# Two layer norms ahead of the first mixture: the second statistic computed from the first

## The chip, the cores and the metric

The kernel runs on one core of one Trainium2 chip. The metric is the device time of one execution in microseconds, and of several executions the median.

## The reference

A batch of 64 images of 224x224x3 goes through a small vision transformer (4 layers, width 128, 8 heads), a class token is put in front, and the 198 tokens of each image pass four residual stages: a decayed softmax attention ("retention"), a mixture of eight experts with GELU, a linear attention, and a mixture of eight experts with ReLU. The part that the change touches is the input of the first mixture. It is normalized twice: once by the plain norm of the residual stage, and once more by the norm of the mixture itself.

```python
def layer_norm(x, g, b):                       # inside the first mixture, EPS = 1e-05
    m = x.mean(-1, keepdims=True)
    v = ((x - m) ** 2).mean(-1, keepdims=True)
    return (x - m) / jnp.sqrt(v + EPS) * g + b

def _L0_ffn_ref(x, ...):
    xn = layer_norm(x, ln_g, ln_b)
    ...                                        # gates and experts read xn
    return layer_norm(x + combined, out_g, out_b)

h = h + _L0_attn_ref(_layernorm(h, axis=-1), ...)
h = h + _L0_ffn_ref(_layernorm(h, axis=-1), ...)      # x of the mixture is a norm of h
h = h + _L1_attn_ref(_layernorm(h, axis=-1), ...)
h = h + _L1_ffn_ref(_layernorm(h, axis=-1), ...)
```

If v is the variance of h and EPS the small constant, the first norm divides by sqrt(v + EPS). The variance of its result is exactly v / (v + EPS), and the second norm divides by the root of that plus EPS.

## The kernel before

**Layout.** Activations lie with the 128 features on the partitions and the tokens in the free dimension. Two images (396 columns) form one unit of work of a group, and there are two groups, A and B, with buffers, PSUM banks and semaphores of their own (hA and hB, zA and zB, psA and psB). A group goes through the whole network with its two images in one round. A loop of 2 iterations holds 8 rounds each, so there are 16 rounds of both groups. Everything is float32; a matmul of 128x128 by 128x396 shows up as two records.

**Order.** `stream` lists the operations of one group with what each of them follows. `merged` puts the lists of both groups into one order by a planner: it knows a latency and a step for each operation (`TIMES`, the first two numbers) and a favour (the third), takes the operation that can start first, and lets another operation of the same engine go ahead if it could start within `YIELD` steps of that and has the higher favour. `AHEAD` is a handicap of group A, and `LOAD_COUNTS` says which share of a table load of ScalarE counts in the start that is compared. Each engine then carries out its operations strictly in that order, with waits on semaphores. Nothing is decided at run time.

**Tables.** ScalarE needs one table for exp and ln ("log"), one for the exact GELU of the transformer, and one for the tanh GELU of the first mixture. Where the order of ScalarE changes from one to another, a table is loaded (L1004 for log, ahead of the function for the others). Square, copy and ReLU are in every table.

**The two norms.** `centered` (kind `ln_full`) is: a matmul with the centering matrix into PSUM bank 1 (L791), two reads of it by ScalarE, one that copies it to `G.u` and one that squares it to `G.sq` (L1016, L1017), a matmul of the squares with the averaging matrix into bank 0 (L787, which is the variance in every row), ln and exp on it in place (L1022, L1024), and a product on VectorE (L1149), `G.z = G.u * rstd`. `G.u` and `G.sq` are slots of the tile called work. `normalized` (kind `ln_z`) follows ahead of the first mixture: a square of `G.z` on ScalarE (L1013), the averaging matmul again (L787), ln and exp (L1022, L1024), and the product `G.u = G.z * rstd` (L1149). Gates (L956) and experts (up L965, activation L1104, down L980) of the first mixture read `G.u`; `G.z` is needed after it, for the sum that `moe0_out` normalizes.

**Around it.** In the mixture TensorE runs `up` (L965) two blocks ahead of `down` (L980), and ScalarE's activation (L1104) stands between them. VectorE picks the experts from the gates (L1232 to L1265), their weights are turned by TensorE (L971), read by ScalarE (L1109), written to memory by a DMA of SyncE (L1357) and read back, spread over all partitions (L1363), before VectorE may weight an expert's result (L1273, L1278). The images of the next round are loaded by SyncE (L544) at the beginning of the second mixture.

Of the kernel before, what the change touches and what calls it, by code (L numbers as in the profile page):

```python
# [16 lines left out]
ALU = mybir.AluOpType  # L17
# [69 lines left out]
class Group:  # L87
# [10 lines left out]
    "attn": {"av": (0.88, 0.81, -5544.2), "exp": (0.498, 0.381, 715.6), "o_sum": (0.373, 0.271, 488.5),  # L98
        "o_read": (0.336, 0.216, -4641.1), "o_scale": (0.358, 0.272, -2081.2), "proj": (0.602, 0.429,
        4592.7), "proj_add": (0.415, 0.331, 5490.5), "rsum": (0.771, 0.696, 7735.2), "st": (0.612,  # L100
        0.543, -8252.1)},
    "conv": {"conv": (2.817, 2.653, -6586.2), "zero": (0.127, 0.077, -785.7), "conv_h": (0.363, 0.303,
        -1153.1)},
    "linear": {"av": (0.88, 0.81, 5375.3), "decay": (1.039, 0.963, -1402.1), "floor": (0.57, 0.486, -5899.6),
        "k_scale": (0.57, 0.488, -5325.7), "norm": (0.831, 0.665, 3631), "o_read": (0.501, 0.401,
        3995.1), "proj": (0.854, 0.69, -3106.6), "proj_add": (0.567, 0.507, -4281), "q_scale": (0.56,
        0.5, -6718.4), "qk": (0.829, 0.665, -4484.7), "qk_square": (0.501, 0.381, -1300.2), "rnorm":
        (1.19, 1.097, -1865.2), "st": (0.712, 0.742, 4941.4), "v": (1.037, 0.873, -6639.3), "v_read":
        (0.597, 0.497, -896.4)},
    "ln_full": {"center": (0.905, 0.665, -4134.6), "center_read": (0.891, 0.778, -8123.3), "rstd": (1.081,  # L110
        1.111, 2265.3), "scale": (0.566, 0.484, -1534.8), "stat": (0.829, 0.665, 7573.7)},
    "ln_h": {"rstd": (0.751, 0.667, -1965.3), "scale": (0.36, 0.277, -1342.9), "square": (0.367, 0.259,
        -906.2), "stat": (0.602, 0.432, 12499.8)},
    "ln_z": {"rstd": (1.082, 0.994, -13202), "scale": (0.566, 0.506, 653.6), "square": (0.523, 0.423, 14640),
        "stat": (0.829, 0.665, -4669)},
    "mlp": {"fc1": (0.5, 0.402, -1774), "fc2": (0.499, 0.338, 4208.6), "fc2_add": (0.42, 0.333, -16567),
        "gelu": (0.584, 0.489, 14337.6)},
    "moe": {"acc": (0.571, 0.488, 239.2), "ct_read": (0.49, 0.381, -6004.6), "down": (0.828, 0.665,
        -23873.4), "gap_exp": (0.206, 0.112, 5886.2), "gate": (0.806, 0.662, 6625), "gateT": (0.505,
        0.341, -9173.1), "gates": (1.9, 1.85, 10094.3), "hid_relu": (0.591, 0.474, 1378.8), "hid_tanh":  # L120
        (0.591, 0.489, -2384.6), "rows_out": (3.9, 0.5, 4000.2), "cb_load": (4.4, 0.5, -1008.6),
        "x_load": (12.5, 2.52, 4630.5), "columns": (2.86, 2.8, 1865.4), "term": (0.629, 0.538, -2174.8),
        "top": (1.349, 1.379, -7192.5), "up": (0.828, 0.665, -6635.6)},
    "moe0_out": {"affine": (0.705, 0.608, 7146.5), "out_add": (0.571, 0.511, 5749.9), "rstd": (1.082, 1.112,
        4061.3), "scale": (0.566, 0.506, 4589.3), "square": (0.532, 0.432, 12770.3), "stat": (0.933,
        0.769, -416.8), "sum_z": (0.57, 0.51, 6979.5)},
    "moe1_out": {"out_add": (0.57, 0.51, -17031.4), "out_read": (0.597, 0.497, -9707.8), "out_turn": (0.68,
        0.517, 4826)},
    "qkv": {"k_low": (0.627, 0.539, -16694.5), "k_read": (0.679, 0.564, -7187.2), "max": (0.968, 0.886,
        -5554.7), "max_parts": (0.569, 0.401, -8024.3), "max_rows": (0.527, 0.364, 1619.1), "q_mask":  # L130
        (0.67, 0.566, 571.1), "q_shift": (0.62, 0.537, -7515.6), "q_both": (0.629, 0.569, 4795.4), "qk":
        (0.829, 0.665, 2067), "smax": (0.427, 0.356, 4611.7), "k_fix": (0.679, 0.659, -2274.9), "v":
        (1.037, 0.967, 2422.8), "v_read": (0.636, 0.477, -6185)},
    "retention": {"av": (1.507, 1.345, -6699.3), "exp": (0.742, 0.642, -4301.2), "max": (0.56, 0.487, -14847.3),
        "max_parts": (0.389, 0.329, -1198.6), "o_scale": (1.166, 1.094, 7284.4), "probsum": (1.505,
        1.343, 5939), "q_read": (0.492, 0.381, -9318.5), "q_round": (0.367, 0.307, -6764.8), "qk":
        (0.829, 0.665, -19035.3), "rsum": (1.018, 0.918, -13405.1), "smax": (0.51, 0.35, -15084.1),
        "st": (1.463, 1.3, -1461.7), "v": (1.036, 0.873, -8104.5), "v_read": (0.597, 0.494, -3001)},
    "tower_out": {"tower_out": (0.682, 0.622, -6983.1)},
# [246 lines left out]
YIELD = 0.226  # L386
# [1061 lines left out]
```

## Time and profile before

| | us |
|---|---|
| median of 3 runs | 6913.05 (6911.37 to 6920.68) |
| the profiled execution | 6908.62 |
| its span, from the first to the last instruction | 6906.9 |
| TensorE busy | 6117.7 (89%) |
| ScalarE busy | 4816.9 (70%) |
| VectorE busy | 3604.3 (52%) |
| mean granted clock of TensorE | 0.987 of full speed |

Busy time is the time in which an engine carried out at least one instruction; the span of TensorE that is not busy, some 790 us, is time in which it waited. The 16 rounds follow each other about every 423.4 us, and one interval, across the two iterations of the loop, is 452.1 us.

### The profile page before, as it was taken

To read this page: it belongs to the slowest core of one execution; us is meant where nothing else is said; L and a number is where in the kernel's file an instruction comes from. 1 tells how busy PE (TensorE), PEld (TensorE's weight loads), DVE (VectorE), ACT (ScalarE), POOL (GpSimd) and SP (SyncE) were. 2 spreads that over 40 slices of the span, in tenths; PEclk is the share of its full clock that TensorE was granted. 3 is DMA by queue.
4 is the path that set the end of the run, shared out by engine and by line. 5 is a ranking of instruction groups with operands and counts; after the bars stand their busy time and mean duration, and the time that the engine had idled before them with its cause. 6 is when DMAs were issued, how large, how long until landed. Compare 5 with 4: busy or idle time off the path is not lost. (4 is left out here: it accounts for less than half of the span.)

```text
span 6906.9 us, 113635 instructions
## 1 busy us (share of the span) xinstructions
PE 6117.7 (89%) x41316; PEld 3916.4 (57%) x41316; DVE 3604.3 (52%) x8540; ACT 4816.9 (70%) x10026; POOL 549.2 (8%) x622
## 2 busy tenths in 40 slices
PE   7898988989889898898978989889898998989888
PEld 5555555555555555555555555555655555555554
DVE  5546355463654636456355463645636456364553
ACT  3857768587685866758658586675867758677685
POOL 1000010010101001010010100101001010010100
PEclk8999999999999999999989999999999999999999
DMA  4030030301203021030210302103030030300303
GB/s 95 6 61 4 22 47 8 60 3 33 36 15 54 1 40 29 17 52 1 50 19 15 54 1 40 29 18 51 1 52 17 20 49 1 62 7 20 49 7 62
DMA packets 190284, 209.12 MB, mean 30 GB/s; under 512 B 16692, under 2 KB 188352, under 8 KB 189088
## 3 DMA queue, kind: packets, MB, share of 16 engines
q1 hardware_dynamic: 176704, 195.26, 15.9%
q10 hardware_dynamic: 13024, 6.49, 0.4%
q8 instruction: 343, 5.62, 0.3%
q14 instruction: 213, 1.74, 0.1%
HBM read 194.39 MB, written 7.30 MB: 29 GB/s over the span
## 5 line engine op out<-in xcount | busy, mean ns | idle before, releaser
L1104 ACT ACTIVATE workA<-psA,vec 128x396 f32<-128x396 f32 x768 | 445.6, 590 | 542.3 <-PE psA L965 539.1
L1104 ACT ACTIVATE workB<-psB,vec 128x396 f32<-128x396 f32 x768 | 444.8, 590 | 433.5 <-PE psB L965 428.2
L980 PE MATMUL psA<-workA,w 128*128 128x396 f32 x1536 | 644.3, 507 | 11.0 <-DVE q_bfA L1273 11.0
L980 PE MATMUL psB<-workB,w 128*128 128x396 f32 x1536 | 640.2, 506 | 0.0
L1055 ACT ACTIVATE workB<-psB 99x396 f32<-99x396 f32 x1024 | 459.1, 507 | 93.0 <-PE psB L846 83.5
L1171 DVE TENSOR_REDUCE negmB<-psB 99x4 f32<-99x788 f32 x512 | 486.6, 970 | 17.3 <-PE psB L821 17.2
L1171 DVE TENSOR_REDUCE negmA<-psA 99x4 f32<-99x788 f32 x512 | 489.7, 970 | 11.1 <-PE psA L821 11.1
L1055 ACT ACTIVATE workA<-psA 99x396 f32<-99x396 f32 x1024 | 457.8, 504 | 31.2 <-PE psA L846 30.7
L965 PE MATMUL psA<-workA,w 128*128 128x396 f32 x1024 | 431.3, 506 | 15.2 <-ACT workA L1104 14.2
L965 PE MATMUL psB<-workB,w 128*128 128x396 f32 x1024 | 426.6, 501 | 18.7 <-ACT workB L1104 18.7
L980 PEld LDWEIGHTS psB<-workB,w 128*128 128x128 f32 x1536 | 287.1, 191 | 208.2 <-issue 11.6
L980 PEld LDWEIGHTS psA<-workA,w 128*128 128x128 f32 x1536 | 280.7, 190 | 203.1 <-issue 18.5
L846 PE MATMUL psA<-q_partsA,keysA 64*99 64x198 f32 x4096 | 310.9, 269 | 83.6 <-ACT workA L1055 79.2
L1004 ACT ACT_TABLE_LOAD x290 | 372.1, 1283 | 5.1
L846 PE MATMUL psB<-q_partsB,keysB 64*99 64x198 f32 x4096 | 314.8, 272 | 51.1 <-ACT workB L1055 42.1
L846 PEld LDWEIGHTS psA<-q_partsA,keysA 64*99 64x99 f32 x4096 | 230.5, 162 | 197.5 <-issue 169.6
L846 PEld LDWEIGHTS psB<-q_partsB,keysB 64*99 64x99 f32 x4096 | 232.9, 164 | 168.1 <-issue 132.1
L821 PE MATMUL psB<-keysB,q_partsB 64*99 64x198 f32 x2048 | 217.9, 287 | 88.4 <-DVE negmB L1171 39.9
L965 PEld LDWEIGHTS psB<-workB,w 128*128 128x128 f32 x1024 | 189.4, 190 | 166.7 <-ACT workB L1104 39.0
L821 PE MATMUL psA<-keysA,q_partsA 64*99 64x198 f32 x2048 | 217.8, 287 | 74.1 <-DVE negmA L1171 42.1
L1013 ACT ACTIVATE workB<-hB 128x198 f32<-128x198 f32 x288 | 100.0, 368 | 257.6 <-DVE hB L1141 142.3
L787 PE MATMUL psB<-workB,meanm 128*128 128x198 f32 (+1 forms) x768 | 241.0, 409 | 41.8 <-ACT workB L1013 37.6
(363 smaller groups left out, 12587.7 us busy)
## 6 DMA issues: line engine op xcount, KB each, us to landing
arenaA<-in_x SPq DMA_DIRECT2D x204, 189.0 KB, 10.1
arenaB<-in_x SPq DMA_DIRECT2D x204, 189.0 KB, 9.9
qB<-gate_rows SPq DMA_DIRECT2D x128, 198.0 KB, 3.1
gate_rowsB<-gate_rows SPq DMA_DIRECT2D x128, 198.0 KB, 3.8
qA<-gate_rows SPq DMA_DIRECT2D x128, 198.0 KB, 3.5
gate_rowsA<-gate_rows SPq DMA_DIRECT2D x128, 198.0 KB, 3.5
w<-in_m_w SPq DMA_DIRECT2D x2, 2048.0 KB, 13.9
out<-workB ACTq DMA_DIRECT2D x16, 198.0 KB
```

What stands on the lines that cost most here:

```text
L787: pe.matmul(o, meanm[:, :], G.sq[:, cols], start=True, stop=True)\
L821: mm = pe.matmul(G.ps[0:TT, 2 * par + half, qt * TOK:(qt + 1) * TOK], G.q_parts[r, grp, b * TOK + qt * TT:b * TOK + (qt + 1) * TT], G.k_hi ...
L846: mm = pe.matmul(G.ps[0:TT, (2 * i + half) % 3, kt * TOK:(kt + 1) * TOK], keys[r, 2 * grp + par, keys_of], G.q_parts[r, 2 * part + grp, b ...
L965: pe.matmul(bank(G, i % 2), w1[n][:, i, :], src[:, :], start=True, stop=True)\
L980: pe.matmul(bank(G, 2 + e % 2), w2[n][:, i, :], G.hid[:, i % 4, :], start=(f == 0), stop=(f == ft - 1)).then_inc(S["down"], 1)
L1004: act.preload_act_table_set("natural_log_exp_and_others")
L1013: act.activation(G.sq[:, cols], (G.h if kind == "ln_h" else G.z)[:, cols], ACT.Square).then_inc(S["sq"], 1)
L1055: act.activation(G.ring[0:TT, i % RING, :], G.ps[0:TT, i % 3, 0:2 * TOK], ACT.Exp, scale=HD ** -0.5).then_inc(S["exp"], 1)
L1104: act.activation(G.hid[:, i % 4, :], bank(G, i % 2), ACT.Gelu_apprx_tanh if n == 0 else ACT.Relu, bias=v("m0_b1" if n == 0 else "m1_b1", i ...
L1171: dve.tensor_reduce(G.negm[:, h0:h0 + 3:2, b, :], src, X, ALU.max, negate=True).then_inc(S["max"], 1)
```

## The change

The kinds `ln_full` and `ln_z` ahead of the first mixture become one, `ln_two`. Centering, its two reads and the averaging matmul stay. From the variance ScalarE makes its inverse (ln, then exp with scale -1, `var_inverse`) and, from the same ln, the first factor (exp with scale -0.5, `rstd_once`). VectorE multiplies variance and inverse (`var_ratio`), which is the variance of the first norm's result, and ScalarE makes the second factor of it (ln and exp, `rstd_twice`). VectorE applies the factors one after the other (`scale_once`, `scale_twice`). The table of times and favours, and three constants of the planner, have new values, so the order of all engines is a new one everywhere.

```diff
 TIMES = {
-    "attn": {"av": (0.88, 0.81, -5544.2), "exp": (0.498, 0.381, 715.6), "o_sum": (0.373, 0.271, 488.5),
...
-    "ln_z": {"rstd": (1.082, 0.994, -13202), "scale": (0.566, 0.506, 653.6), "square": (0.523, 0.423, 14640),
-        "stat": (0.829, 0.665, -4669)},
...
+    "attn": {"av": (0.88, 0.81, -7744.9), "exp": (0.497, 0.381, 542.3), "o_sum": (0.373, 0.271, 1125.9),
...
+    "ln_two": {"center": (0.828, 0.665, -5719.8), "center_read": (0.891, 0.776, -6874.2), "stat": (0.828,
+        0.665, 8517.8), "var_inverse": (1.081, 0.993, -748.5), "var_ratio": (0.566, 0.484, -2733.3),
+        "rstd_once": (0.5, 0.38, 1662.9), "scale_once": (0.566, 0.484, -2605.8), "rstd_twice": (1.081,
+        0.994, -15662.9), "scale_twice": (0.556, 0.474, 347.9)},
...
+def normalized_twice(add, after):
+
+    stat = add("pe", "stat", 0, add("act", "center_read", 0, add("pe", "center", 0, after)))
+    inverse = add("act", "var_inverse", 0, stat)
+    ratio = add("dve", "var_ratio", 0, inverse)
+    once = add("dve", "scale_once", 0, add("act", "rstd_once", 0, inverse))
+    return add("dve", "scale_twice", 0, add("act", "rstd_twice", 0, ratio), once)
...
-        step("ln_full", 1, rnd, lambda add: centered(add, last))
-        step("ln_z", 0, rnd, lambda add: normalized(add, last))
+        step("ln_two", 0, rnd, lambda add: normalized_twice(add, last))
...
-YIELD = 0.226
-AHEAD = -14.8
-LOAD_COUNTS = 0
+YIELD = 0.118
+AHEAD = -14.2
+LOAD_COUNTS = 0.414
...
+                        elif op == "var_inverse":
+                            act.wait_ge(S["stat_psum"], at["stat_psum"] + 1)
+                            act.activation(bank(G, 1), bank(G, 0), ACT.Ln, bias=eps[:, 0:1]).then_inc(S["log"], 1)
+                            act.wait_ge(S["log"], at["log"] + 1)
+                            act.activation(G.sq, bank(G, 1), ACT.Exp, scale=-1.0).then_inc(S["var_inverse"], 1)
+                        elif op == "rstd_once":
+                            act.wait_ge(S["var_inverse"], at["var_inverse"] + 1)
+                            act.activation(bank(G, 1), bank(G, 1), ACT.Exp, scale=-0.5).then_inc(S["rstd"], 1)
+                        elif op == "rstd_twice":
+                            act.wait_ge(S["ratio"], at["ratio"] + 1)
+                            act.activation(bank(G, 0), G.sq, ACT.Ln, bias=eps[:, 0:1]).then_inc(S["log"], 1)
+                            act.wait_ge(S["log"], at["log"] + 2)
+                            act.activation(bank(G, 0), bank(G, 0), ACT.Exp, scale=-0.5).then_inc(S["rstd"], 1)
...
+                        elif op == "var_ratio":
+                            dve.wait_ge(S["var_inverse"], at["var_inverse"] + 1)
+                            dve.tensor_tensor(G.sq, bank(G, 0), G.sq, ALU.mult).then_inc(S["ratio"], 1)
+                        elif op == "scale_once":
+                            dve.wait_ge(S["rstd"], at["rstd"] + 1)
+                            dve.tensor_tensor(G.z[:, :], G.u, bank(G, 1), ALU.mult).then_inc(S["z"], 1)
+                        elif op == "scale_twice":
+                            dve.wait_ge(S["rstd"], at["rstd"] + 2)
+                            dve.wait_ge(S["z"], at["z"] + 1)
+                            dve.tensor_tensor(G.u, G.z[:, :], bank(G, 0), ALU.mult).then_inc(S["z"], 1)
```

## Rows read from the trace of the kernel before

**Rows 1.** The page: busy time, share of the span and instructions of each engine.
```profile
PE 6117.7 (89%) x41316; PEld 3916.4 (57%) x41316; DVE 3604.3 (52%) x8540; ACT 4816.9 (70%) x10026; POOL 549.2 (8%) x622
```

**Rows 2.** Windows of one round: us, busy us (and instructions) of PE, PEld, DVE, ACT, POOL, then clock, DMA.
```profile
976.60:1168.60 192.00, 164.17 (x1580) 114.49 (x1579) 124.11 (x277) 160.15 (x375) 15.96 (x24) 1.00 0.01 1
...
745.00:791.00 46.00, 41.49 (x178) 25.50 (x179) 16.67 (x71) 39.75 (x68) 0.00 (x0) 1.00 0.12 32
...
818.00:863.00 45.00, 43.09 (x183) 23.76 (x182) 16.46 (x30) 29.17 (x47) 0.00 (x0) 1.00 0.12 23
...
880.00:900.00 20.00, 14.57 (x76) 7.88 (x76) 9.18 (x18) 6.44 (x13) 5.67 (x2) 0.83 0.19 62
```

**Rows 3.** Timeline (start us, us, engine, line), group B's two norms, group A one stage behind.
```profile
748.53 0.56 ACT L1022 ACTIVATE psB<-psB,eps 128x396 f32<-128x396 f32 x1
...
749.12 0.48 ACT L1024 ACTIVATE psB<-psB 128x396 f32<-128x396 f32 x1
...
749.65 0.56 DVE L1149 TENSOR_TENSOR zB<-workB,psB 128x396 f32<-128x396 f32 x1
...
750.32 0.53 ACT L1013 ACTIVATE workB<-zB 128x396 f32<-128x396 f32 x1 [0.72 <-DVE zB L1149]
750.76 0.50 ACT L1016 ACTIVATE workA<-psA 128x396 f32<-128x396 f32 x1
...
751.16 0.49 ACT L1017 ACTIVATE workA<-psA 128x396 f32<-128x396 f32 x1
...
752.87 0.56 ACT L1022 ACTIVATE psA<-psA,eps 128x396 f32<-128x396 f32 x1
...
753.61 0.86 PE L956 MATMUL psB<-wg,workB 128*99 128x8 f32 x8 [0.97 <-DVE workB L1149]
...
755.75 1.49 PE L795 MATMUL psA<-zA,wret 128*128 128x396 f32 x4
```

**Rows 4.** Windows, as rows 2, of the same place in two of the 16 rounds.
```profile
748.29:753.59 5.30, 2.67 (x7) 0.89 (x6) 2.11 (x6) 4.26 (x10) 0.00 (x0) 1.00 0.00 0
...
6281.67:6286.97 5.30, 2.66 (x7) 0.89 (x6) 2.11 (x6) 4.26 (x10) 0.00 (x0) 1.00 0.00 0
```

**Rows 5.** Timeline, group A's two norms beside group B's first mixture.
```profile
774.71 1.28 ACT L1004 ACT_TABLE_LOAD   x1
...
776.00 0.56 ACT L1022 ACTIVATE psA<-psA,eps 128x396 f32<-128x396 f32 x1
...
777.23 0.83 PE L980 MATMUL psB<-workB,w 128*128 128x396 f32 x2
777.43 0.57 DVE L1278 TENSOR_TENSOR q_bfB<-q_bfB,workB 128x396 f32<-128x396 f32 x1
...
778.40 0.59 ACT L1104 ACTIVATE workB<-psB,vec 128x396 f32<-128x396 f32 x1
...
779.04 0.93 PE L965 MATMUL psB<-workB,w 128*128 128x396 f32 x2 [0.99 <-ACT workB L1104]
779.81 0.83 PE L787 MATMUL psA<-workA,meanm 128*128 128x396 f32 x2
780.48 0.83 PE L980 MATMUL psB<-workB,w 128*128 128x396 f32 x2
780.62 1.28 ACT L1004 ACT_TABLE_LOAD   x1
...
783.80 0.79 PE L956 MATMUL psA<-wg,workA 128*99 128x8 f32 x8
```

**Rows 6.** Timeline of SyncE's queue, in group B's second mixture.
```profile
872.99 0.29 SPq L1357 DMA_DIRECT2D gate_rows<-ctB  x1
...
881.29 0.83 SPq L1363 DMA_DIRECT2D qB<-gate_rows  x2
```

**Rows 7.** Groups of instructions with shapes: count, busy us, mean ns, idle before and releaser.
```profile
L1104 ACT ACT_TABLE_LOAD x160 | 205.3, 1283 | 2.8
...
L787 PE MATMUL psB<-workB,meanm 128*128 128x396 f32 x192 | 86.2, 531 | 6.8 <-ACT workB L1017 3.9 <-ACT workB L1013 2.9
```

More of the change, by code:

```diff
@@ L97 @@
 TIMES = {
-    "attn": {"av": (0.88, 0.81, -5544.2), "exp": (0.498, 0.381, 715.6), "o_sum": (0.373, 0.271, 488.5),
[L99 to L109, printed above, removed]
@@ L116 @@
[L116 to L123, printed above, removed]
@@ L124 @@
[L124 to L138, printed above, removed]
@@ L139 @@
-    "tower_out": {"tower_out": (0.682, 0.622, -6983.1)},
+    "attn": {"av": (0.88, 0.81, -7744.9), "exp": (0.497, 0.381, 542.3), "o_sum": (0.373, 0.271, 1125.9),
+        "o_read": (0.336, 0.216, -2758.5), "o_scale": (0.357, 0.272, 364.2), "proj": (0.602, 0.429,
+        4609.1), "proj_add": (0.415, 0.331, 2856.1), "rsum": (0.771, 0.696, 10088.5), "st": (0.613,
+        0.542, -6614.4)},
+    "conv": {"conv": (2.817, 2.654, -5736.1), "zero": (0.127, 0.077, -1827.8), "conv_h": (0.362, 0.302,
+        -526.8)},
@@ new lines @@
+    "linear": {"av": (0.88, 0.81, 7920), "decay": (1.04, 0.964, -3742.4), "floor": (0.571, 0.486, -5081.6),
+        "k_scale": (0.57, 0.487, -2488.7), "norm": (0.831, 0.665, 2096.8), "o_read": (0.501, 0.401,
+        3275.9), "proj": (0.853, 0.69, -5595.6), "proj_add": (0.56, 0.5, -4123.4), "q_scale": (0.56,
+        0.5, -8632.8), "qk": (0.829, 0.665, -2655.3), "qk_square": (0.501, 0.381, 1506.1), "rnorm":
+        (1.189, 1.097, -1812.1), "st": (0.915, 0.743, 7663.7), "v": (1.037, 0.873, -8732.8), "v_read":
+        (0.597, 0.497, 398.7)},
@@ new lines @@
+    "mlp": {"fc1": (0.5, 0.402, 313.4), "fc2": (0.499, 0.338, 3261.4), "fc2_add": (0.42, 0.333, -16773.4),
+        "gelu": (0.585, 0.489, 14262.2)},
+    "moe": {"acc": (0.571, 0.489, -794), "ct_read": (0.474, 0.381, -9202.9), "down": (0.828, 0.665,
+        -22811.6), "gap_exp": (0.206, 0.112, 6148), "gate": (0.807, 0.662, 5305.6), "gateT": (0.505,
+        0.341, -8158.4), "gates": (1.9, 1.85, 9855.8), "hid_relu": (0.591, 0.474, 738.9), "hid_tanh":
+        (0.591, 0.489, -1553.3), "rows_out": (3.9, 0.5, 3032.2), "cb_load": (4.4, 0.5, -2410.1),
+        "x_load": (12.5, 2.52, 3355.5), "columns": (2.86, 2.8, 3486.3), "term": (0.629, 0.538, -770.5),
+        "top": (1.352, 1.382, -6946.5), "up": (0.828, 0.665, -8480.4)},
@@ new lines @@
+    "retention": {"av": (1.507, 1.345, -6736.2), "exp": (0.742, 0.642, -2474.7), "max": (0.561, 0.487, -12222.2),
+        "max_parts": (0.389, 0.329, 285.7), "o_scale": (1.165, 1.094, 8611.1), "probsum": (1.504, 1.343,
+        7060.2), "q_read": (0.483, 0.381, -7695.7), "q_round": (0.367, 0.307, -3578.5), "qk": (0.829,
+        0.665, -16148.8), "rsum": (1.018, 0.918, -12549), "smax": (0.51, 0.35, -11425.8), "st": (1.463,
+        1.3, 2365.6), "v": (1.036, 0.872, -9162.8), "v_read": (0.571, 0.494, -298.6)},
@@ L140 @@
+    "tower_out": {"tower_out": (0.684, 0.624, -9382.1)},
 }
@@ L310, in signals @@
         "ln_h": by_image,
-        "ln_z": ln,
+        "ln_two": {"cen_psum": 1, "cen": 1, "sq": 1, "stat_psum": 1, "log": 2, "var_inverse": 1, "ratio": 1, "rstd": 2, "z": 2},
         "ln_full": ln | {"cen_psum": 1, "cen": 1},
@@ L373, in stream @@
     return ops, sorted(at)
-TABLES = {"rstd": "log", "exp": "log", "rsum": "log", "rnorm": "log", "gap_exp": "log", "gelu": "gelu", "hid_tanh": "tanh"}
+TABLES = {"rstd": "log", "var_inverse": "log", "rstd_once": "log", "rstd_twice": "log", "exp": "log", "rsum": "log", "rnorm": "log", "gap_exp": "log", "gelu": "gelu", "hid_tanh": "tanh"}
 HANDOVER = {("act", "pe"): 0.1, ("dve", "pe"): 0.1, ("act", "dve"): 0.035, ("dve", "act"): 0.035, ("pe", "act"):
```

22 lines of the change are left out of this document (15 added, 7 removed).

## The prediction

> **What bounds the kernel now.** I read the page first: TensorE is busy for 89% of the span, ScalarE for 70%, VectorE for 52% [rows 1]. TensorE is what is nearest to full, so a matmul that goes is worth its time wherever TensorE is never idle, and nothing where it waits anyway. Which of the two holds has to be read stage by stage, so I cut one round into windows [rows 2]. The long one, 192 us of transformer layers, has TensorE at 164.2 and ScalarE at 160.2: neither is full, and 28 us of TensorE's idle time in each round lies there, between operations of two groups that wait for each other. The stage of the change, 46 us, has TensorE at 41.5 (4.5 idle) and ScalarE at 39.8. The stretch of the first mixture behind it is almost full (43.1 of 45). A last window, of 20 us, stands out: TensorE is busy for only 14.6 us, and its granted clock has a mean of 0.83. The third view is the timeline of the two places at which the two norms stand, since the groups are at different stages there: B does its norms while A is in short serial steps too [rows 3], and A does its norms while B is in its first mixture [rows 5]. The rounds are alike to a few hundredths of a microsecond [rows 4], so what is read in one counts 16 times, and one microsecond per round is 16 us, or 0.23%.
>
> **What goes and what comes.** Per group and round the change removes one square (0.53 us on ScalarE, L1013 in rows 3), one averaging matmul on TensorE (two records), and its wait. Its records are the first to look for in the new trace [rows 7]. It adds one exp on ScalarE (0.48, by L1024 in rows 3) and one product on VectorE (0.56, by L1149). Ln and exp of the second factor stay. ScalarE's own work is thus unchanged to 0.05 us, VectorE gets 32 x 0.56 = 18 us more and has the room at 52%. The matmul holds TensorE for the distance to the next one behind it, 780.48 - 779.81 = 0.67 us [rows 5]. If all 32 counted in full, that is 21.4 us.
>
> **The chain of B.** Before, from the first ln to the gate's matmul: 753.61 - 748.53 = 5.08 us [rows 3]. After: exp ends at 749.60 as now; the product is then done when L1149 is done now, at 750.21; ln follows at 750.25, exp 0.59 later (the distance of the two in rows 3), to 751.32; the product of 0.57 ends at 751.94, and the gate starts at 752.0. The extra exp starts 0.40 after the one before it (the distance from L1016 to L1017, two reads that don't depend on each other) and is over at 750.0, before the new ln wants ScalarE, so it costs nothing here; if that cover went, it would cost its 0.4. The gate comes 1.6 us earlier. But A's centering reads stand at 750.76 on ScalarE. They would now wait for B's exp until 751.3, 0.57 later. Before, A's ln at 752.87 stood behind B's, so a part of that was already paid; I work it out as 0.4 later for A. TensorE, freed of B's matmul, runs gate and two ups of B (about 0.7 and 2 x 0.67) from 752.0 to 754.0, and then has nothing until A's projections, which come at 755.75 before and some 0.4 later now. Nearly the whole gain of B can be lost in this hole. So B is worth between 0 and 1.6 us per round; I take the middle, 0.8, since the new order may let A's reads go first, and B's activations come a microsecond earlier in any case.
>
> **The chain of A.** Here TensorE works for B until its backlog ends at 777.23 + 0.67 = 777.9 and is idle to 779.04, some 1.1 us, as ScalarE is busy with tables: the log table from 774.71, ln and exp, then the tanh table, first activation at 778.40 [rows 5]. A second pair of loads follows for the second norm from 780.62; no idle time of TensorE comes of it. After, ln and exp, the extra exp and the second ln and exp stand close together, with a gap of some 0.6 us for the product on VectorE, partly filled by the extra exp. So one pair of loads, 2 x 1.28 = 2.57 us of ScalarE per round and 41 us in all, should go, but ScalarE isn't the bound here. In exchange it stays longer at the log table: 776.00 + 1.07 + 0.57 + 0.04 + 1.07 = 778.75, and 1.28 for the load gives an activation at 780.1 in place of 778.40, later still if the product queues behind B's weighting on VectorE. TensorE would stand from 777.9 until A's gate, which now comes at 779.5 to 779.7 in place of 783.80: 1.7 idle for 1.1, less the matmul of 0.67: about zero. If the order puts activations of B in between, the matmul's 0.67 is the gain. I take 0.3 per round.
>
> A rule of the Trainium skill can be weighed against these rows. In rows 5 the function behind a table load starts 1.29 us after the load does (774.71 to 776.00), so a switch costs 1.28 us and nothing more. The page "ScalarE: Activation LUTs", section "What ACT_TABLE_LOAD costs", puts a drain of about 1.38 us on top, some 2.66 us for each switch. By that, as an estimate from that page, the pair that goes would be worth 5.3 us of ScalarE per round in place of 2.57. The trace doesn't agree, and neither figure enters the sum.
>
> **What is moved.** A's gate is 4.1 us earlier and B's 1.6, so A is 2.5 us further ahead of B. Behind this TensorE is full for 40 us, and there a chain that is ready earlier saves nothing by itself. The lead counts first in the window from 880 to 900, where A's linear attention is a chain of short steps and B's second mixture should cover it, but waits for its gate weights: written at 872.99, read back from 881.29, behind the loads of the next images in the DMA queues [rows 6]. TensorE is 5.4 us idle there, and its clock, 1.00 in the windows ahead, has a mean of 0.83 [rows 2]: at the half clock for a third of the window. A lead of A lets more of its chain run while B still has two experts' work. The price of the whole stall is 5.4 us and about 3 us of clock; the shift moves it by between 0 and 2.5 us; nearest are the 0 of rows 2's full stretches, and I take 0.5.
>
> **The new order.** New favours, half the `YIELD` and a `LOAD_COUNTS` of 0.414 reorder every engine in every stage. Counting a load as 0.414 x 1.28 = 0.53 us makes ScalarE stay with a table if other work is due within that time. In rows 5 the works of one table stand further apart than that, so I expect no further loads to go. In the transformer's 192 us the 28 us of idle time can shrink or grow. The trace has no row for another order. Bounds: 1.5 us per round either way, a twentieth of that idle time; I take zero.
>
> **Sum.** 0.8 + 0.3 + 0.5 = 1.6, with the digits kept 1.65 us per round, x 16 = 26 us. The profiled execution took 6908.6 us (span 6906.9 and 1.7 around it): 6882. The median of the runs shown is 4.4 above it, so by that it would be 6887; I name 6884.
>
> **Rivals.**
> (1) Hidden: both holes, the one before A's projections and the one before A's gate, take everything, and only rounding is left: 6895 to 6922. For it speaks that TensorE waits in both places already [rows 3, 5]; against it, that B's activations come earlier and the stretch behind is full.
> (2) Slower, by the log table: ScalarE serves B's first mixture only after both factors of A. It decides once the first activation comes over 0.67 us later than now (the matmul pays for that much) and A's gate doesn't fill the hole. With the product behind B's weighting and sum on VectorE [rows 5] it ends at 778.5, ln and exp at 779.6, the load at 780.9, and the first up follows the activation by 0.64: 781.5. TensorE waits 3.6 instead of 1.1, less 0.67: +1.8 per round, and B's norms give nothing: +29, 6938.
> (3) The order helps: A's lead and the new favours close half of the stall of 880 to 900, 4.2 us per round with its clock: -67, 6842. For it speaks that this stall is regular and only a few us wide, against it that the loads of images still go ahead of the gate weights.
> (4) The order hurts: the transformer's stretch or that stall grows by 2 to 4 us per round, 6945 to 6975.
> (5) The change doesn't do what it says: if the second factor were computed with a table pair of its own, rows 5's pattern of two visits remains, and only the matmuls count, where TensorE is full: 16 x 0.67 = 11, 6900. That falls at the edge of (1).
> The clock rule of the skill is beside (3). The window of 880 to 900 shows 0.83 behind 5.4 us of idle time, and the full stretches 1.00. "TensorE: Matmul & The Clock Gate", section "HAM oscillation — how this bites in real kernels", tells of a kernel whose waits for DMAs make the clock fall again and again; the trace agrees. By it a hole that is closed gives back more than its width, and a new one costs more.
>
> **How the numbers follow.** Forecast (gain of 14 to 50) 0.45; helped by the order 0.14; hidden 0.22; slower by the table 0.12; hurt by the order 0.07. What this kernel's measurement tells from no change is about 0.2%, 13.8 us. Faster 0.59, same 0.22, slower 0.19. The range leaves out the lower half of the helped case and most of the last one: 6825 to 6940. The cases that are faster hold most of the chance, and their likeliest range is 6863 to 6899.
>
> **What would show it.** Averaging matmuls of 396 columns: 160 records in each group instead of 192. Table loads for tanh: 144 instead of 160, one fewer per round, and as many fewer for log [rows 7]. B's chain from the first ln to the gate: 3.5 us instead of 5.1. A's gate within 5 us of its first ln. TensorE's idle time in the stage of the change 4.5 us or less per round where it was 4.5; if more, rival (2). The window of A's linear attention at the same idle time and clock, otherwise (3) or (4). The prediction is wrong if the 192 us of transformer layers change by more than 1.5 us; then the order, not the norms, made the time.

## The result: slower by 1.7%, with fewer instructions

| | before | after |
|---|---|---|
| median, us | 6912.21 (4 runs, 6902.99 to 6920.68) | 7024.31 (4 runs, 7017.72 to 7038.10) |
| ratio to before | | 1.0170, 95% interval 1.0156 to 1.0184 |
| span of the profiled execution, us | 6906.9 | 7036.5 |
| mean granted clock of TensorE | 0.987 | 0.969 |

Forecast was 6884 us in a range of 6825 to 6940. The time lies 84 us above the range.

The page after, with the line of rows 1:

```profile
span 7036.5 us, 113507 instructions
PE 6198.9 (88%) x41252; PEld 3976.5 (57%) x41252; DVE 3628.7 (52%) x8572; ACT 4786.2 (68%) x9994; POOL 543.1 (8%) x622
```

The reader should stop at TensorE here. It has 64 records fewer than before (41252 for 41316, the 32 matmuls of two records) and is busy for 81 us *more*. Fewer instructions that are busy for longer have become slower one by one, and the column that can tell why is the clock. I cut the trace into rounds, from B's gate of the first mixture (L956 before, L966 after) to the next, in windows whose columns are those of rows 2. One round before, then a usual and the fastest one after:

```profile
2446.88:2870.24 423.36, 378.79 (x2572) 241.17 (x2572) 223.21 (x530) 300.53 (x627) 33.32 (x38) 0.99 0.16 28
```

```profile
4240.85:4674.37 433.52, 386.16 (x2569) 246.84 (x2569) 225.00 (x532) 298.77 (x625) 32.88 (x38) 0.97 0.16 28
2917.99:3345.00 427.01, 378.57 (x2568) 241.84 (x2568) 224.61 (x532) 298.71 (x625) 32.88 (x38) 0.99 0.16 28
```

Two rounds of one kernel with the same instructions in the same order are 6.5 us apart (433.52 and 427.01), and TensorE's busy time differs by 7.6 us. What differs in the windows is the clock, 0.97 and 0.99. (The kernel before has such differences too, 422.7 to 425.6 us.) So three amounts can be booked for every kernel, each a mean over the 14 rounds that do not cross the loop's turn: the length; TensorE's idle time (length less busy); and the clock's loss, that is (1 - granted clock) x length, from the unrounded clock of the trace. The granted clock is at one of two levels, 2.4 GHz (1.00) or 1.2 (0.50).

| per round, us | length | idle | clock's loss |
|---|---|---|---|
| before | 423.51 | 44.59 | 3.17 |
| after | 432.10 | 47.75 | 11.70 |
| difference | +8.59 | +3.16 | +8.53 |

The three don't add up exactly, since idle time within a slow stretch is booked in both columns, and since the matmuls that went are in neither (2 x 0.67 = 1.33 us). 14 x 8.59 = 120 us, with 10 at the turn of the loop (462.3 for 452.1) and about -1 ahead of the first gate and behind the last, are the 129.6 us between the spans. By this account the clock is the larger part of the loss, new idle time the smaller. A microsecond of clock's loss need not be a whole microsecond of time, though: a slower TensorE can also fill holes in which it would have waited.

**Where the clock falls.** The timeline of TensorE after, at B's norms (rows 3 show the same place before):

```profile
1182.06 0.93 PE L801 MATMUL psB<-hB,center 128*128 128x396 f32 x2 [1.31 <-DVE hB L1258]
1182.83 0.91 PE L797 MATMUL psA<-workA,meanm 128*128 128x198 f32 x4
1183.97 0.93 PE L797 MATMUL psB<-workB,meanm 128*128 128x396 f32 x2 [0.24 <-ACT workB L1025]
1186.40 1.17 PE L801 MATMUL psA<-hA,center 128*128 128x396 f32 x2 [1.49 <-DVE hA L1247]
1188.64 1.50 PE L966 MATMUL psB<-wg,workB 128*99 128x8 f32 x8 [1.07 <-DVE workB L1173]
1189.99 1.67 PE L797 MATMUL psA<-workA,meanm 128*128 128x396 f32 x2
1191.45 2.66 PE L975 MATMUL psB<-workB,w 128*128 128x396 f32 x4
1193.95 1.49 PE L805 MATMUL psA<-zA,wret 128*128 128x396 f32 x4
```

B's gate takes 1.50 us where it took 0.86 [rows 3], and the averaging matmul behind it 1.67 where one is 0.93 at full clock. The holes before the gate are the ones of the kernel before; what is gone is the matmul that stood in the last of them. The ten microseconds ahead of B's gate and the ten behind it, first before and then after:

```profile
743.61:753.61 10.00, 5.79 (x18) 2.31 (x16) 4.21 (x10) 7.30 (x19) 0.00 (x0) 1.00 0.00 0
753.61:763.61 10.00, 10.00 (x57) 6.97 (x58) 5.42 (x30) 6.73 (x13) 0.00 (x0) 1.00 0.12 37
```

```profile
1178.64:1188.64 10.00, 5.88 (x24) 3.30 (x22) 4.75 (x11) 8.10 (x18) 0.00 (x0) 0.92 0.00 1
1188.64:1198.64 10.00, 10.00 (x43) 6.96 (x44) 4.87 (x28) 5.99 (x12) 0.00 (x0) 0.74 0.01 3
...
1418.64:1428.64 10.00, 9.79 (x38) 7.17 (x38) 6.84 (x11) 4.27 (x9) 0.00 (x0) 0.52 0.01 2
```

TensorE is busy for 5.8 of 10 us ahead of the gate in both kernels, and only after the change the clock is at 0.74 behind it, when TensorE is full and each lost clock costs time. The last row is a second place, 230 us behind the gate in the transformer layers: TensorE is busy all through, at 0.52. By places, the mean loss per round after is 2.4 us around B's gate (from 10 us ahead of it to 10 behind; before: 0.0), 1.6 in the next 50 us, most of it behind A's gate (0.0), 2.2 in A's linear attention, 130 to 150 us behind B's gate (2.6), and 3.7 from 220 to 250 us behind it (0.5). The other 1.8 us lie elsewhere behind 180 us.

**The steps of the chains**, group A's norms after (ScalarE and TensorE; rows 5 before):

```profile
1211.51 1.28 ACT L1014 ACT_TABLE_LOAD   x1
1212.81 0.56 ACT L1028 ACTIVATE psA<-psA,eps 128x396 f32<-128x396 f32 x1
1213.40 0.50 ACT L1030 ACTIVATE workA<-psA 128x396 f32<-128x396 f32 x1
1213.93 0.48 ACT L1033 ACTIVATE psA<-psA 128x396 f32<-128x396 f32 x1
1214.54 0.59 ACT L1036 ACTIVATE psA<-workA,eps 128x396 f32<-128x396 f32 x1
1215.17 0.48 ACT L1038 ACTIVATE psA<-psA 128x396 f32<-128x396 f32 x1
1215.67 1.28 ACT L1125 ACT_TABLE_LOAD   x1
1216.96 1.07 ACT L1125 ACTIVATE workB<-psB,vec 128x396 f32<-128x396 f32 x2
```

```profile
1214.03 0.83 PE L990 MATMUL psB<-workB,w 128*128 128x396 f32 x2
1216.31 0.86 PE L966 MATMUL psA<-wg,workA 128*99 128x8 f32 x8 [1.45 <-DVE workA L1173]
```

From the first ln to the gate it is 3.50 us, and B's chain is 3.50 too (ln at 1185.14, gate at 1188.64). The averaging matmuls and tables, for comparison with rows 7:

```profile
L1014 ACT ACT_TABLE_LOAD x274 | 351.5, 1283 | 4.9
L1125 ACT ACT_TABLE_LOAD x144 | 184.8, 1283 | 2.5
...
L797 PE MATMUL psB<-workB,meanm 128*128 128x396 f32 x160 | 71.3, 527 | 11.3 <-ACT workB L1025 10.9 <-ACT workB L1021 0.4
```

The instructions that were counted in advance came as counted. What was not counted made the time.

### The profile page after: what moved, and what is told of

The parts are those of the page before. It is cut to its first block and busy times, and to the rows that moved or that the text cites. A ratio compares the mean times of both kernels' runs of the same rounds, so it can differ in the third digit from the quotient of the medians.

```text
span 7036.5 us, 113507 instructions
## 1 busy us (share of the span) xinstructions
PE 6198.9 (88%) x41252; PEld 3976.5 (57%) x41252; DVE 3628.7 (52%) x8572; ACT 4786.2 (68%) x9994; POOL 543.1 (8%) x622
## 5 line engine op out<-in xcount | busy, mean ns | idle before, releaser
L990 PE MATMUL psB<-workB,w 128*128 128x396 f32 x1536 | 653.1, 513 | 28.3 <-DVE q_bfB L1304 28.3
L990 PE MATMUL psA<-workA,w 128*128 128x396 f32 x1536 | 650.6, 509 | 14.6 <-DVE q_bfA L1304 13.5
L975 PE MATMUL psA<-workA,w 128*128 128x396 f32 x1024 | 439.6, 514 | 14.5 <-ACT workA L1125 13.9
L975 PE MATMUL psB<-workB,w 128*128 128x396 f32 x1024 | 451.5, 528 | 0.2 <-ACT workB L1125 0.2
L990 PEld LDWEIGHTS psB<-workB,w 128*128 128x128 f32 x1536 | 289.2, 195 | 245.9 <-issue 51.2
L975 PEld LDWEIGHTS psB<-workB,w 128*128 128x128 f32 x1024 | 207.4, 204 | 159.9 <-issue 31.6
L797 PE MATMUL psA<-workA,meanm 128*128 128x198 f32 (+1 forms) x736 | 236.7, 418 | 46.9 <-ACT workA L1021 30.2
```

What stands on the lines that cost most here:

```text
L797: pe.matmul(o, meanm[:, :], G.sq[:, cols], start=True, stop=True)\
L975: pe.matmul(bank(G, i % 2), w1[n][:, i, :], src[:, :], start=True, stop=True)\
L990: pe.matmul(bank(G, 2 + e % 2), w2[n][:, i, :], G.hid[:, i % 4, :], start=(f == 0), stop=(f == ft - 1)).then_inc(S["down"], 1)
```

## The experiments

Two theories stood against each other at first. *Clock*: without its second matmul, the norms' stage no longer keeps TensorE's clock up. *Order*: the new order of everything else (favours and the planner's constants) makes the loss. All ratios are to runs of the kernel before that were taken beside them. Its medians went from 6906 to 6938 us from one such set to the next, so ratios are to be compared, not times, where two kernels are not of one set.

**The change in two halves**

norms_alone, an edit of the changed kernel:

```diff
-YIELD = 0.118
-AHEAD = -14.2
-LOAD_COUNTS = 0.414
+YIELD = 0.226
+AHEAD = -14.8
+LOAD_COUNTS = 0
...
```

The times and favours of all kinds of work but ln_two are those of before too.

> The new two norms, but all other entries of the planner's table and its three constants as before the change. Clock theory (without the second averaging matmul the holes of TensorE in the norms' stage grow sparse enough that the clock halves behind them, some 9 us per round): the fall of the clock behind B's gate stays, 7000 to 7040 us. Order theory (the new order of everything else makes the loss): this one has the old order, so 6885 to 6915 us, with the clock near 0.987.

Measured: 6938.53 us, ratio 1.0040 (1.0026 to 1.0054). Per round: length 425.62, idle 45.80, clock's loss 5.67. Neither theory had it: it is neither 7000 nor 6900. The fall around B's gate is there, though, 2.2 us per round (0.0 before), with the old order around it. The ten microseconds ahead of and behind one of B's gates:

```profile
2437.63:2447.63 10.00, 5.65 (x24) 3.30 (x22) 4.75 (x11) 8.10 (x18) 0.00 (x0) 1.00 0.00 0
2447.63:2457.63 10.00, 10.00 (x39) 6.58 (x40) 4.00 (x27) 6.02 (x12) 0.00 (x0) 0.66 0.00 0
```

order_alone, an edit of the kernel before:

```diff
-YIELD = 0.226
-AHEAD = -14.8
-LOAD_COUNTS = 0
+YIELD = 0.118
+AHEAD = -14.2
+LOAD_COUNTS = 0.414
...
```

The times and favours of all kinds of work but ln_z are the new ones too.

> The two norms as before the change, with the second square and averaging matmul, but the new table of times and favours and the new constants for all the rest. Clock theory: the matmul is still in the hole, so the clock stays up in the norms' stage; only the 3 us per round of idle time that the new order adds remain, about 6950 to 6960 us. Order theory: as slow as the changed kernel, 7020 us or more.

Measured: 6966.61 us, ratio 1.0090 (1.0070 to 1.0110). Idle 47.81 (+3.2 on before), clock's loss 3.54 (+0.4), length 426.73. This fits the clock theory's expectation in kind, 7 us dearer. The clock stays up at B's gate; the ten microseconds ahead of one and behind it:

```profile
2447.66:2457.66 10.00, 5.80 (x18) 2.32 (x16) 4.21 (x10) 7.30 (x19) 0.00 (x0) 1.00 0.00 0
2457.66:2467.66 10.00, 10.00 (x57) 6.97 (x58) 5.42 (x30) 6.60 (x13) 0.00 (x0) 1.00 0.10 26
```

The +0.4 of clock's loss is a balance of two changes, however. In A's linear attention the loss is 0.0 for 2.6 before, and from 180 us behind the gate on, mostly in the transformer's layers, it is 3.4 for 0.6. So the new order by itself brings 3.2 us of idle time and moves the clock's loss more than it adds to it; the norms by themselves bring 2.5 us of clock's loss and 1.2 us of idle time; and the two together bring 8.5 us of clock's loss. In length that is 2.11 + 3.22 = 5.3 us per round separately, 8.59 together. Why the two together cost 3.3 us more than their sum is not shown.

**Work that nobody uses**

The two kernels add matmuls whose result nothing reads; the rest of the computation is unchanged.

```diff
 pe.matmul(o, meanm[:, :], G.sq[:, cols], start=True, stop=True)\
     .then_inc(S["stat_psum"], 1)
+if kind == "ln_two":
+    for _ in range(1):
+        pe.matmul(bank(G, 2), center[:, :], G.h[:, :], start=True, stop=True)
```

That is filler1. filler3 has range(2) there, and two more behind the centering matmul of each group:

```diff
 pe.matmul(bank(G, 1), center[:, :], G.h[:, :], start=True, stop=True).then_inc(S["cen_psum"], 1)
+if kind == "ln_full" and n == 0:
+    for _ in range(2):
+        pe.matmul(bank(G, 3), center[:, :], G.h[:, :], start=True, stop=True)
```

> The changed kernel with one idle matmul of 128x396 (centering matrix by h, into a bank that nobody reads at that time) right behind the averaging matmul of the two norms, in both groups: work that nobody uses, in the same order. Clock theory: it puts the removed activity back and the clock behind B's gate falls less or not at all, 6960 to 7000 us. Order theory: work added to a nearly full engine, 7024 to 7045 us.

Measured: 6977.43 us, ratio 1.0104 (1.0085 to 1.0124). Adding 32 matmuls of 0.67 us, 21 us of work, took 0.7% *off* the changed kernel (1.0170). Clock's loss 5.72 for 11.70, idle 46.91, length 427.38. Of the 6.0 us of loss that went, only 0.7 lie around B's gate, where 1.7 remain; 1.6 lie behind A's gate, 1.5 in A's linear attention and 2.1 from 220 to 250 us behind B's gate. The last two places have no filler near them, so a filler also changes where the clock falls far behind it.

> The changed kernel with two such unused matmuls behind the averaging matmul of the two norms and two behind the centering matmul of the norm ahead of the retention, so that both holes ahead of B's gate (1.8 and 1.6 us) are mostly filled. Clock theory: no fall of the clock in the norms' stage, 6940 to 6980 us in spite of 64 to 128 more matmuls. Order theory: 7030 to 7080 us.

Measured: 6986.40 us, ratio 1.0110 (1.0091 to 1.0129). The loss around B's gate and in A's norms is 0.0 in each round, the total loss 4.75; the added work costs some of it again (length 428.76). It lies just above the range of the clock theory. The loss from 220 us behind the gate on is still 4.2 us, nearly as in the changed kernel (4.8). These two are the plainest evidence that the clock is a cause and not only an account: by the order theory both had to be slower than the changed kernel, and both are faster. They take back 0.6 to 0.7 of the 1.7%, with 1.3 and 5.4 us of added work per round.

**Filling holes alone**

A smaller filler, 0.2 us a piece, placed only where TensorE waits anyway. `keep` is called behind B's averaging matmul and A's centering matmul ahead of B's gate (first pair of numbers), and behind A's averaging matmul ahead of the linear attention and its second norm (second pair). Again nothing reads the results. The wait ahead of the last call is a part of the edit.

```diff
+def keep(G, times, k=3):
+    for _ in range(times):
+        pe.matmul(G.ps[:, k, NC:512], center[:, :], meanm[:, 0:512 - NC], start=True, stop=True)
...
+if kind == "ln_two" and g == 1: keep(G, 6)
+if kind == "ln_full" and n == 0 and g == 0: keep(G, 5)
+if kind == "ln_full" and n == 2 and g == 0: keep(G, 6)
...
+if i == 1 and g == 0:
+    pe.wait_ge(S["v"], at["v"] + 1)
+    keep(G, 9, 2)
```

> The kernel of norms_alone (new norms, old order) with short unused matmuls (128x116, constants, into columns of a bank that nobody uses) only in the two holes of TensorE ahead of B's gate: six behind B's averaging matmul, five behind A's centering matmul. Clock theory: the fall behind B's gate, 2.1 us per round in norms_alone, goes, some 34 us: about 6905 us. If instead the idle time and not the clock were the cost, 6938 us or more, since the holes stay as wide.

Measured: 6935.84 us, ratio 1.0025 (1.0014 to 1.0036), for 1.0040 of norms_alone. A miss, and a telling one. The fall behind B's gate is gone (the clock is 1.00 from 10 us ahead of it to 10 behind), but the loss per round is still 4.63 us: at A's linear attention it has grown from 2.6 to 3.2 us. Cut by instructions instead of windows (means over 13 rounds), the stretch from B's centering matmul to B's first projection of the linear attention takes 94.58 us before, 96.53 in norms_alone and 95.05 in keep_norms. So the fall at B's gate costs about 1.5 us of time per round, for 2.2 us of clock's loss. Of that, 1.1 us are lost again in the stretch from A's projection of the linear attention to its next gate (27.16 us for 26.03), and the round as a whole is only 0.2 us shorter (425.40 for 425.62). The windows around B's gate, and then around that place:

```profile
2428.32:2438.32 10.00, 8.08 (x46) 6.07 (x44) 4.75 (x11) 8.10 (x18) 0.00 (x0) 1.00 0.00 0
2438.32:2448.32 10.00, 9.56 (x54) 6.46 (x55) 5.36 (x30) 6.86 (x14) 0.00 (x0) 1.00 0.04 11
2568.32:2578.32 10.00, 5.12 (x33) 3.06 (x33) 3.95 (x8) 4.77 (x9) 3.04 (x2) 1.00 0.14 52
2578.32:2588.32 10.00, 10.00 (x41) 4.78 (x42) 5.66 (x11) 0.59 (x1) 0.00 (x0) 0.53 0.24 59
```

keep_norms_chain adds the second pair, 6 and 9, to that.

> As keep_norms, and in addition six such matmuls behind the averaging matmul ahead of A's linear attention and nine behind its second norm, in the hole of some 5 us that the kernel before has too. Clock theory: the second fall, 2.7 us per round, goes as well: about 6865 us, faster than both kernels. Otherwise as keep_norms or slower.

Measured: 6902.57 us, ratio 0.9967 (0.9955 to 0.9979). Clock's loss 1.71, length 423.25. Faster than both kernels as expected, by less than expected (the clock theory had 6865).

> The kernel before the change with the unused matmuls only in the hole of A's linear attention. Clock theory: its own loss there, 2.5 us per round, goes: 40 us, about 6870 us. If unused matmuls only cost: 6912 or more.

Measured: 6904.30 us, ratio 0.9974 (0.9964 to 0.9985). The old norms with the filler in the linear attention alone. Slower than the clock theory's 6870. The loss there went to 0.0, but 0.6 us per round now fall around B's gate and 1.7 (0.5 before) in the transformer's layers, 220 to 250 us behind it; in all 2.93 for 3.17. The idle time fell by 3.65 us, most of it by what the filler itself fills. The round is only 0.18 us shorter (423.33 for 423.51).

keep_after is the changed kernel, its own order left, with all four: 6, 5, 6 and 9.

> The changed kernel, its own order, with the unused matmuls in both places. Clock theory: of the 11.7 us per round lost to the half clock, the shares behind B's gate, in A's norms and in A's linear attention go, some 6 to 8 us: 6900 to 6930 us. Order theory: only the clock's share that norms_alone showed (2.5 us per round) can go: 6985 us or more.

Measured: 6987.69 us, ratio 1.0091 (1.0070 to 1.0112). By its number that is the order theory's range, 6985 or more, and a miss for the clock theory. The windows tell more. The loss around B's gate and in A's linear attention is 0.0, but 9.51 us per round remain: 8.5 us of it from 180 to 250 us behind the gate, where the changed kernel had lost 4.4. Holding the clock in two places moved most of the loss to a third. So what the new order costs can't be had back by holding the clock at the norms and in the linear attention.

keep_less is keep_norms_chain with fewer of them, 19 in a round for 26:

```diff
-keep(G, 6)
+keep(G, 4)
...
-keep(G, 5)
+keep(G, 3)
...
-keep(G, 6)
+keep(G, 3)
```

> As keep_norms_chain, with fewer unused matmuls where they are not needed to fill a hole: four and three ahead of B's gate, three and nine in A's linear attention. If the clock still holds everywhere, 6895 to 6903 us, at least as fast; if the holes are then wide enough for it to fall, 6915 us or more.

Measured: 6898.26 us, ratio 0.9943 (0.9926 to 0.9959), the fastest of all. One round, and around A's linear attention:

```profile
2434.49:2857.72 423.23, 380.97 (x2606) 244.88 (x2606) 224.23 (x532) 300.61 (x627) 33.34 (x38) 1.00 0.16 28
...
2564.49:2574.49 10.00, 7.54 (x56) 5.46 (x54) 3.91 (x8) 4.81 (x9) 4.73 (x2) 1.00 0.24 81
2574.49:2584.49 10.00, 9.90 (x67) 5.20 (x67) 6.53 (x13) 2.27 (x4) 0.00 (x0) 1.00 0.23 62
```

**Which part of the order**

Three more kernels part the constants from the times and favours. old_constants is the changed kernel with the three old constants, new_constants is norms_alone with the three new ones, and load_counts is norms_alone with one new one:

```diff
-YIELD = 0.118
-AHEAD = -14.2
-LOAD_COUNTS = 0.414
+YIELD = 0.226
+AHEAD = -14.8
+LOAD_COUNTS = 0
```

```diff
-YIELD = 0.226
-AHEAD = -14.8
-LOAD_COUNTS = 0
+YIELD = 0.118
+AHEAD = -14.2
+LOAD_COUNTS = 0.414
```

```diff
-LOAD_COUNTS = 0
+LOAD_COUNTS = 0.414
```

> The changed kernel with its new times and favours, but YIELD, AHEAD and LOAD_COUNTS as before (0.226, -14.8, 0). If the three constants make the 3 us per round of idle time that order_alone added, it comes to some 6935 to 6955 us, near norms_alone; if the favours do, it stays at 7000 us or more.

Measured: 6959.57 us, ratio 1.0034 (1.0023 to 1.0045); length 425.28, idle 45.73, loss 5.42. The time is 5 us above the expected range; by the ratio it is norms_alone again (1.0040). With the old constants the new times and favours change nothing, and the changed kernel's loss beyond norms_alone comes with the three new constants.

> The kernel of norms_alone (new norms, old times and favours) with the three new constants (0.118, -14.2, 0.414). The other half of the square: by the constants as cause 6990 us or more; by the favours 6930 to 6950 us.

Measured: 7092.37 us, ratio 1.0217 (1.0200 to 1.0234); idle 48.57, loss 8.98, and a turn of the loop of 504.7 us. As expected of the constants. With them the favours do matter: the changed kernel, with the new ones, has 1.0170.

> The kernel of norms_alone with LOAD_COUNTS alone at 0.414. If counting the table load is what costs, this has the loss of new_constants; otherwise it is within 10 us of norms_alone, 6938.

Measured: 7182.18 us, ratio 1.0345 (1.0327 to 1.0362); length 443.33, idle 52.23, loss 22.69. Neither of the two expected outcomes. One constant of the planner, on top of norms_alone (1.0040), costs 3.1%, more than the whole loss of the changed kernel.

That left the question which constant does it in the changed kernel itself. Each of three kernels sets one back:

```diff
-LOAD_COUNTS = 0.414
+LOAD_COUNTS = 0
...
-YIELD = 0.118
+YIELD = 0.226
...
-AHEAD = -14.2
+AHEAD = -14.8
```

In this order these are load_zero, yield_back and ahead_back. A fourth, yield_new, is norms_alone with YIELD = 0.118 for 0.226.

> The changed kernel with LOAD_COUNTS alone back at 0. If it is the constant that costs, ratio 1.003 to 1.006, as old_constants; if YIELD or AHEAD do, 1.012 or more.

Measured: 7067.22 us, ratio 1.0214 (1.0197 to 1.0231). Not the constant by itself. Its table loads are more than before the change [rows 7]:

```profile
L1014 ACT ACT_TABLE_LOAD x322 | 413.1, 1283 | 5.7
L1125 ACT ACT_TABLE_LOAD x192 | 246.3, 1283 | 3.4
```

> The changed kernel with YIELD alone back at 0.226. If YIELD is the cause, at most 1.008; if it is AHEAD or the three together, 1.012 or more.

Measured: 7402.11 us, ratio 1.0713 (1.0688 to 1.0738); length 457.72, idle 61.52, loss 35.52.

> The changed kernel with AHEAD alone back at -14.8. If AHEAD is the cause, at most 1.008; if YIELD or the three together, 1.012 or more.

Measured: 7015.12 us, ratio 1.0142 (1.0124 to 1.0161).

> The kernel of norms_alone (new norms, old favours, AHEAD and LOAD_COUNTS) with YIELD alone at 0.118. If YIELD is enough by itself, 1.015 or more; otherwise 1.002 to 1.008, as norms_alone.

Measured: 7105.41 us, ratio 1.0280 (1.0256 to 1.0303).

All kernels with the new norms and without fillers, side by side:

| kernel | favours | YIELD | AHEAD | LOAD_COUNTS | ratio |
|---|---|---|---|---|---|
| norms_alone | old | 0.226 | -14.8 | 0 | 1.0040 |
| old_constants | new | 0.226 | -14.8 | 0 | 1.0034 |
| the changed kernel | new | 0.118 | -14.2 | 0.414 | 1.0170 |
| new_constants | old | 0.118 | -14.2 | 0.414 | 1.0217 |
| load_counts | old | 0.226 | -14.8 | 0.414 | 1.0345 |
| yield_new | old | 0.118 | -14.8 | 0 | 1.0280 |
| load_zero | new | 0.118 | -14.2 | 0 | 1.0214 |
| yield_back | new | 0.226 | -14.2 | 0.414 | 1.0713 |
| ahead_back | new | 0.118 | -14.8 | 0.414 | 1.0142 |

So no single constant is the cause. `YIELD` or `LOAD_COUNTS` alone at its new value is enough to spoil norms_alone, and none of the three alone, set back, mends the changed kernel. With the new norms, the old three together give 1.003 to 1.004 whatever the favours; the six other settings give 1.014 to 1.071, and the changed kernel's own three, with its own favours, are among the better ones. The old three fit each other in these runs, and the order that they make is what the changed kernel gave up. Which place in the order does it was not found.

The same nine kernels settle what belongs to the norms. In each of them the clock's loss around B's gate is between 1.9 and 3.4 us per round. With the old norms it is 0.0 before, 0.2 in order_alone and 0.6 in keep_before_chain.

**Is there anything in the new norms?** The fillers make a nearly equal comparison possible, since with them the clock's loss is below 2 us per round.

keep_before is the kernel before, and keep_old_constants is old_constants, each with the fillers of keep_less (4, 3, 3 and 9).

> The kernel before the change, its own norms and order, with the unused matmuls exactly as in keep_less (four and three ahead of B's gate, three and nine in A's linear attention). keep_less had 0.994. If the new norms are worth something once the clock holds, this is slower than it, 0.997 to 0.999 by the 0.67 us of a matmul per round and group; if only the clock mattered, it is the same, 0.994.

Measured: 6902.07 us, ratio 0.9977 (0.9965 to 0.9989). By the ratio that is the first of the two outcomes; the rounds below say otherwise.

> The changed kernel with its own favours, the old constants, and the unused matmuls as in keep_less. By the clock 0.992 to 0.996, as keep_less, since old_constants and norms_alone agreed too; if the favours matter, it lies outside.

Measured: 6917.93 us, ratio 1.0004 (0.9993 to 1.0016). Outside the range, 16 us slower than keep_before, which ran beside it.

| same fillers | norms | favours | length | idle | clock's loss |
|---|---|---|---|---|---|
| keep_before | old | old | 423.08 | 41.00 | 1.95 |
| keep_less | new | old | 423.03 | 42.22 | 1.58 |
| keep_old_constants | new | new | 423.02 | 42.11 | 1.83 |

The length of a round is the same to 0.06 us. With the clock nearly held, the new norms are worth nothing per round: what the two matmuls give, TensorE waits for instead (idle 1.1 to 1.2 us more). The three ratios differ (0.9943, 0.9977, 1.0004), and in the profiles the difference lies outside these rounds. keep_old_constants has 459.8 us at the turn of the loop where keep_less has 452.3, 324.9 ahead of the first gate for 319.6, and 204.8 behind the last for 200.6. keep_before has 328.9 ahead of the first gate. Why these ends differ stays open. The intervals of keep_less and keep_before don't overlap, but their medians, 6898 and 6902, stand beside runs of the kernel before with medians of 6938 and 6919, so how much faster keep_less is as a whole stays open. Four versions beat both kernels of this case (keep_less, keep_norms_chain, keep_before_chain, keep_before), and all four have fillers in A's linear attention; the new norms without them are slower than the kernel before.

## Why the prediction was wrong, step by step

- **The counts** were right: 160 records of averaging matmuls in each group, 144 loads for tanh, 274 for log, VectorE +24 us for 18.
- **B's chain**: right, 3.50 us for the 3.5 forecast. That the hole ahead of A's projections takes the gain was seen, but half of it was still booked (0.8 us per round). Measured with the old order, norms_alone has 1.2 us more idle time per round than before for the 1.3 us of the two matmuls that went, and with the clock nearly held (keep_less and keep_before) the rounds are equal. Nearly the whole gain went into holes, as in rival (1).
- **A's chain**: right in the changed kernel: the gate 3.50 us behind the first ln, the first activation 5.45 us behind the load (1216.96 - 1211.51; forecast 780.1 - 774.71 = 5.4), TensorE idle 1.6 us ahead of the gate (forecast 1.7). The reason given for the pair of loads that goes was wrong. It was said that the second factor follows too closely for a load in between. In norms_alone and old_constants, whose LOAD_COUNTS is 0, tanh activations do go in between, the chain of A takes 7.08 us, and the loads stay at 160 and 162. At this place the pair goes by LOAD_COUNTS: in load_counts the chain is 3.50 us again, although its total of tanh loads is still 160. That the pair is worth nothing was said and is not tested by itself.
- **What is moved**: the lead of A was to give 0.5 us per round at A's linear attention. The loss of clock there is 2.2 us for 2.6, the idle time in its twenty microseconds (130 to 150 behind B's gate) 5.2 for 3.4. No gain. The new idle time comes in norms_alone too (5.2) and not in order_alone (3.4).
- **The clock** is the step that failed. It was treated as a property of one stall, of 880 to 900, and appeared in the sum and in rivals (3) and (4) only there. The stage of the change was read as TensorE idle for 4.5 us per round with a clock of 1.00 [rows 2, 4], and each step in it was priced as if it stayed at 1.00. The matmul taken out of a hole was priced at 0 to +0.67 us gained, never below zero. Around B's gate the clock's loss is 2.2 us per round with the old order (norms_alone) and 2.4 in the changed kernel, for 0.0 before; by keep_norms some 1.5 us of it are time.
- **The new order** was given zero, and 1.5 us per round as a bound. It measured +3.2 us per round by itself (order_alone), and with the new norms far more, by way of the clock: 8.59 for the whole. "A twentieth of that idle time" had no row behind it. This is the second step that failed, and the larger one: norms_alone is 1.0040, and the rest up to 1.0170 comes only with the new order. The prediction's own sign for this, transformer layers changed by more than 1.5 us, came: from its first projection of queries and keys to its last matmul of the layers, group A takes 203.1 us for 200.4 before and group B 218.4 for 212.1 (norms_alone 200.4 and 212.0, order_alone 201.5 and 216.2). Rival (4) had the sign of the change and one of its places at 0.07, not the clock as its cause, and its top, 6975, lies 49 us below the median.
- **The sentence on the clock rule** of the Trainium skill ("TensorE: Matmul & The Clock Gate", section "HAM oscillation — how this bites in real kernels") stood beside rival (3) as what a closed hole would give back. The traces agree in part. filler1 gives back 6 us of clock per round with 1.3 us of useless work, and the thinned-out stage costs more than it saves. But in keep_norms two holes are filled and the round is only 0.2 us shorter. It should have been asked of every hole of the stage that the change thins out.
- **Small things in the working**: 0.8 + 0.3 + 0.5 is 1.6 and not 1.65, and the rounds are alike to a few hundredths only at the place of rows 4; as a whole they take 422.7 to 425.6 us. Neither would have changed the forecast by more than 1 us, but the second is where the clock could have been seen.
- **The sentence on table loads**: in the changed kernel a function follows its load by 1.30 and 1.29 us (1211.51 to 1212.81, 1215.67 to 1216.96). No drain on top is seen, as in rows 5.

## What to carry to other kernels

When an instruction of TensorE is removed from a stretch in which TensorE is mostly waiting, read the granted clock of the full stretch behind it, and price the removal below zero too: here it held the clock up. When a change comes with a new order for everything, try the two halves apart; an order that was found for one set of constants is no bound on what another one costs. And compare rounds of the same kernel among themselves before comparing kernels: two rounds with equal instructions and different lengths point at the clock at once.

## What was not expected of the hardware

- Rounds with the same instructions in the same order took 427.0 and 433.8 us in one execution, as the clock fell at more or fewer places (loss 5.3 and 13.7 us). The shortest is the seventh of the loop in both iterations; why that one was not settled.
- The busy share ahead of a fall does not by itself tell it: 5.79 us of 10 before the change and 1.00 behind, 5.65 in norms_alone and 0.66 behind. What else decides was not settled here.
- A loss removed at one place came back in part at another: in keep_norms from B's gate to A's linear attention (3.2 us for 2.6), in keep_after to the stretch from 180 to 250 us behind the gate (8.5 us for 4.4), though the instructions of these stretches, fillers apart, were the same. Why the later place becomes worse stays open.
- Unused matmuls, 0.2 us each and 19 in a round, made the kernel with the new norms faster by about 1% (ratios 0.9943 and 1.0040 to the kernel before), and the kernel before by 0.2% (0.9977).
